# The recurrence of a fused decoder block, taken in pairs of channel tiles

## The edit

The four key tiles are transposed together in step 0, into four PSUM banks, and exponentiated together. Tiles 2 and 3 keep their terms in the buffer of the keys. The logarithms and the exponentials of a pair of tiles follow each other, in steps 2 and 6. The sums get a leading column of zeros, so that `fill` and `quotient` take whole rows and the separate first column goes. The calls of VectorE and TensorE are placed in other steps.

```diff
-        sum_v = sb("sum_v", [P, N], F32)
-        sum_e = sb("sum_e", [P, N], F32)
+        sum_v = sb("sum_v", [P, NB, T + 1], F32)
+        sum_e = sb("sum_e", [P, NB, T + 1], F32)
...
-        now, before = (lambda a: seqs(a)[:, :, 1:T]), (lambda a: seqs(a)[:, :, 0:T - 1])
+        e_of = lambda c_: e_[:, c_, :] if c_ < 2 else kt[:, c_ - 2, :]
+        ev_of = lambda c_: ev[:, c_, :] if c_ < 2 else kt[:, c_, :]
+        KEY_BANKS, OUT_T = (T0, T1, bank(4), bank(5)), (T0, T1, T0, T1)
...
                 def weighted(g, c_):
-                    b = c_ % 2
-                    dve.wait_ge(v_in[b], 16 * (g * 2 + c_ // 2 + 1))
+                    dve.wait_ge(v_in[c_ % 2], 16 * (g * 2 + c_ // 2 + 1))
                     dve.wait_ge(e_ready, g * KH + c_ + 1)
-                    wait(dve, y_ready, g * KH + c_ - 1)
-                    dve.tensor_tensor(ev[:, b, :], e_[:, b, :], vT[:, b, :], ALU.mult).then_inc(ev_ready, 1)
-                    wait(dve, yT, g * KH + c_ - 1)
-                    dve.tensor_scalar(seqs(yt[:, b, :])[:, :, 0:1], seqs(vT[:, b, :])[:, :, 0:1], -1.0, None,
-                                      ALU.mult).then_inc(y_first, 1)
+                    dve.tensor_tensor(ev_of(c_), e_of(c_), vT[:, c_ % 2, :], ALU.mult).then_inc(ev_ready, 1)
...
                 def fill(g, c_):
-                    for total, term in ((sum_e, e_), (sum_v, ev)):
-                        k(dve.scalar_tensor_tensor(now(term[:, b, :]), now(term[:, b, :]), bonus[:, c_:c_ + 1],
-                                                   before(total[:, :]), ALU.mult, ALU.add))
+                    for total, term in ((sum_e, e_of(c_)), (sum_v, ev_of(c_))):
+                        k(dve.scalar_tensor_tensor(seqs(term), seqs(term), bonus[:, c_:c_ + 1], total[:, :, 0:T],
+                                                   ALU.mult, ALU.add))
...
                     for step in range(KI):
-                        if step == 9 and live(w):
-                            add(w, 2)
                         if live(f):
                             hidden(f, step)
                         if live(w):
@@ -1331,33 +1322,33 @@
                                 scan(w, 1)
                             if step == 2:
                                 fill(w, 1)
-                                quotient(w, 0)
+                                weighted(w, 2)
+                                scan(w, 2)
                             if step == 3:
-                                quotient(w, 1)
+                                fill(w, 2)
+                                weighted(w, 3)
                         if step == 3 and live(s):
                             shared_q2T(s)
                         if live(w):
-                            if step == 3:
-                                weighted(w, 2)
                             if step == 4:
-                                scan(w, 2)
-                                add(w, 0)
+                                quotient(w, 0)
+                                quotient(w, 1)
                             if step == 5:
-                                fill(w, 2)
-                                weighted(w, 3)
-                            if step == 6:
                                 scan(w, 3)
-                                add(w, 1)
+                                fill(w, 3)
+                            if step in (6, 7):
+                                add(w, step - 6)
+                            if step == 8:
+                                quotient(w, 2)
+                            if step == 9:
+                                quotient(w, 3)
+                            if step == 10:
+                                add(w, 2)
+                        if step in (5, 6) and live(s):
+                            shared_out(s, 2 * (step - 5))
+                            shared_out(s, 2 * (step - 5) + 1)
+                        if live(n):
                             if step == 7:
-                                fill(w, 3)
-                                quotient(w, 2)
-                            if step == 8:
-                                quotient(w, 3)
-                        if step in (4, 5) and live(s):
-                            shared_out(s, 2 * (step - 4))
-                            shared_out(s, 2 * (step - 4) + 1)
-                        if live(n):
-                            if step == 6:
                                 gain(n)
                             if step == 9:
                                 factors_up(n)
...
-                def inverse(g, c_):
-                    b = c_ % 2
-                    act.wait_ge(filled, (g * KH + c_) * 2 + 2)
-                    wait(act, y_ready, g * KH + c_ - 1)
-                    act.activation(now(inv[:, b, :]), now(e_[:, b, :]), ACT.Ln, scale=lift[:, 0, c_:c_ + 1]).then_inc(logged, 1)
-                    act.wait_ge(logged, g * KH + c_ + 1)
-                    act.activation(now(inv[:, b, :]), now(inv[:, b, :]), ACT.Exp, bias=lift[:, 1, c_:c_ + 1],
-                                   scale=-1.0).then_inc(inv_ready, 1)
+                    act.wait_ge(kT, g * KH + max(c_ + 1, 0 if c_ < 2 else KH))
+                    if c_ < 2:
+                        wait(act, y_ready, (g - 1) * KH + c_ + 1)
+                    act.activation(e_of(c_), KEY_BANKS[c_], ACT.Exp).then_inc(e_ready, 1)
+
+                def inverses(g, pair):
+                    for c_ in pair:
+                        act.wait_ge(filled, (g * KH + c_) * 2 + 2)
+                        wait(act, y_ready, g * KH + c_ - 1)
+                        act.activation(inv[:, c_ % 2, :], e_of(c_), ACT.Ln, scale=lift[:, 0, c_:c_ + 1]).then_inc(logged, 1)
+                    for c_ in pair:
+                        act.wait_ge(logged, g * KH + c_ + 1)
+                        act.activation(inv[:, c_ % 2, :], inv[:, c_ % 2, :], ACT.Exp, bias=lift[:, 1, c_:c_ + 1],
+                                       scale=-1.0).then_inc(inv_ready, 1)
...
                             gate(f, step)
                         if live(w):
                             if step == 0:
-                                exponent(w, 0)
-                                exponent(w, 1)
-                            if step in (1, 2):
-                                inverse(w, step - 1)
-                            if step in (3, 4):
-                                exponent(w, step - 1)
-                            if step in (6, 7):
-                                inverse(w, step - 4)
+                                for c_ in range(KH):
+                                    exponent(w, c_)
+                            if step == 2:
+                                inverses(w, (0, 1))
+                            if step == 6:
+                                inverses(w, (2, 3))
                         if step == 0 and live(s):
                             quantise_hidden(s)
-                        if step == 5 and live(n):
+                        if step == 4 and live(n):
                             for j in range(G):
                                 shared_normalise(n, j)
...
                     else:
-                        pe.wait_ge(e_ready, g * KH + (1 if c_ == 2 else 3))
-                    transposes(T1 if c_ == 1 else T0, lambda j: kt[:, j, c_ * P:(c_ + 1) * P]).then_inc(kT, 1)
+                        wait(pe, out_ready, (g - 1) * G)
+                        pe.wait_ge(s_out, (g + 1) * G)
+                    transposes(KEY_BANKS[c_], lambda j: kt[:, j, c_ * P:(c_ + 1) * P]).then_inc(kT, 1)
...
-                    pe.wait_ge(y_first, g * KH + c_ + 1)
-                    if c_:
-                        pe.wait_ge(added, g * KH + c_)
+                    if c_ < 2:
+                        pe.wait_ge(e_ready, g * KH + c_ + 1)
                     else:
-                        pe.wait_ge(e_ready, g * KH + 2)
-                    transposes(T1, lambda j: yt[:, c_ % 2, j * P:(j + 1) * P]).then_inc(yT, 1)
+                        pe.wait_ge(added, g * KH + c_ - 1)
+                    transposes(OUT_T[c_], lambda j: yt[:, c_ % 2, j * P:(j + 1) * P]).then_inc(yT, 1)
...
@@ -1633,6 +1627,7 @@
                     pe.wait_ge(s_q2, g + 1)
                     wait(pe, out_ready, (g - 2) * G)
                     wait(pe, s_out, g * G)
+                    wait(pe, e_ready, g * KH - 1)
...
                 def shared_down(g, j):
                     pe.wait_ge(s_q2Tr, g + 1)
                     wait(pe, out_ready, (g - 2) * G)
+                    wait(pe, e_ready, g * KH)
                     if j >= 2:
                         pe.wait_ge(s_out, g * G + j - 1)
                     for k in range(KF):
@@ -1656,15 +1652,10 @@
...
                         if live(w):
                             if step == 0:
-                                keys(w, 0)
-                                keys(w, 1)
-                            if step == 2:
-                                keys(w, 2)
```

(50 more changed lines are left out.)

## The computation

```python
x = x + attn(layernorm(x))                 # routed experts + shared expert
x = x + wkv(decay, bonus, k=layernorm(x), v=ctx)
x = x + ffn(layernorm(x))                  # silu(x Wg) * (x Wu), Wd, then divided by its rms

# wkv, per channel, without the running maximum that the reference keeps for range:
#   e[t] = exp(k[t]);  A = B = 0 at the start of each of 16 sequences of 256 tokens
#   y[t] = (A + exp(u) e[t] v[t]) / (B + exp(u) e[t])
#   A = exp(-exp(w)) A + e[t] v[t];  B = exp(-exp(w)) B + e[t]
```

## Where the time went without the edit

| | before |
|---|---|
| median of 3 runs (lowest to highest) | 1307.11 us (1305.47 to 1311.25) |
| the profiled execution: its time, its span | 1309.12 us, 1307.3 us |
| granted TensorE clock, mean over the span | 0.859 |
| TensorE busy | 955.0 us (73%) |
| VectorE busy | 814.8 us (62%) |
| ScalarE busy | 723.5 us (55%) |
| GpSimd busy | 366.1 us (28%) |
| chain that ended last: TensorE, ScalarE, VectorE, issue | 37%, 16%, 11%, 8% |
| table loads ahead of the Silu of `gate` (L1435) | 49, 62.9 us |
| table loads ahead of the logarithm, of the exponential after it (from 560 us on) | 24 and 24, 30.8 us each |

### Its profile

One profiled execution on the slowest core, in us unless ns is written; L12 is line 12 of the kernel. 1 busy time (PEld: TensorE's weight loads), 2 busy tenths in 40 slices (PEclk: granted clock), 3 DMA queues, 4 the chain that ended last, 5 costly groups with the idle time before them and its releaser, 6 DMA issues.

```text
span 1307.3 us, 13732 instructions
## 1 busy us (share of the span) xinstructions
PE 955.0 (73%) x4540; PEld 466.9 (36%) x4540; DVE 814.8 (62%) x1400; ACT 723.5 (55%) x1093; POOL 366.1 (28%) x323
## 2 busy tenths in 40 slices
PE   7901013555142288998998999799799899999997
PEld 3301001333011143443444444344344444444443
DVE  7576036778267967857866876776776676664111
ACT  3463435776346567648647746674864763673220
POOL 1044774541022023322321331232132133221120
PEclk9955556777566588999999899899899989999999
DMA  9232242432512010030002002002000100100000
GB/s 339 109 50 98 101 138 69 129 122 85 181 48 65 16 41 14 27 99 25 7 25 73 1 17 79 3 1 82 17 1 25 41 1 17 49 1 17 17 1 33
DMA packets 46150, 73.93 MB, mean 57 GB/s; under 512 B 13765, under 2 KB 14917, under 8 KB 46080
## 3 DMA queue, kind: packets, MB, share of 16 engines
q1 hardware_dynamic: 38272, 60.41, 13.9%
q0 software_dynamic: 7808, 12.65, 3.6%
HBM read 68.78 MB, written 14.73 MB: 64 GB/s over the span
## 4 chain that ended last, share of the span: by engine, by line
PE 37%; ACT 16%; DVE 11%; issue 8%; POOL 1%; DMA 0%; SPq 0%; ACTq 0%; DVEq 0%; POOLq 0%
PE psum L1610 6%; PE psum L1608 6%; PE psum L1609 6%; PE psum L1592 5%; PE psum L1593 5%; PE psum L1595 4%; ACT L1435 3%; DVE hidden L1229 3%; ACT silu L1435 2%; PE psum L1550 2%; ACT L1421 2%; PE psum L1628 2%; ACT inverse L1421 2%; ACT inverse L1423 2%; PE psum L1648 2%
## 5 line engine op out<-in xcount | busy, mean ns | idle before, releaser
L1592 PE MATMUL psum<-xh,w_gu_h 128*128 128x512 f16 x704 | 273.3, 388 | 23.5 <-DVE hidden L1229 20.4
L1593 PE MATMUL psum<-xlo,w_gu_h 128*128 128x512 f16 x704 | 272.6, 387 | 0.0
L1119 POOL TENSOR_TENSOR hidden_l<-hidden,hidden_h 128x512 f16<-128x512 f32 x88 | 118.8, 1350 | 403.9 <-ACT hidden_h L1439 403.9
L1595 PE MATMUL psum<-xh,w_gu_l 128*128 128x512 f16 x704 | 181.3, 380 | 0.0
L1229 DVE SCALAR_TENSOR_TENSOR hidden<-psum,kd,silu 128x512 f32<-128x512 f32 x88 | 65.9, 749 | 145.1 <-ACT silu L1435 145.0
L1609 PE MATMUL psum<-w_d,hidden_h 128*128 128x512 bf16 x352 | 133.4, 379 | 0.0
L1608 PE MATMUL psum<-w_d,hidden_h 128*128 128x512 f16 x352 | 133.4, 379 | 0.0
L1610 PE MATMUL psum<-w_d,hidden_l 128*128 128x512 f16 x352 | 133.4, 379 | 0.0
L1592 PEld LDWEIGHTS psum<-xh,w_gu_h 128*128 128x128 f16 x704 | 70.2, 100 | 110.6 <-DVE hidden L1229 24.1
L1439 ACT ACTIVATE hidden_h<-hidden 128x512 f16<-128x512 f32 x88 | 55.4, 630 | 97.8 <-DVE hidden L1229 97.8
L1435 ACT ACTIVATE silu<-psum,kd 128x512 f32<-128x512 f32 x88 | 60.2, 684 | 72.2 <-PE psum L1595 71.7
(11 more groups left out here) (280 smaller groups left out, 1880.7 us busy)
## 6 DMA issues: line engine op xcount, KB each, us to landing
arena<-in_x SPq DMA_DIRECT2D x8, 1024.0 KB, 13.3
x_ring<-in_x SPq DMA_DIRECT2D x8, 1024.0 KB, 5.6
vT<-in_ctx SPq DMA_DIRECT2D x32, 256.0 KB, 2.8
out<-hidden SPq DMA_DIRECT2D x32, 256.0 KB, 2.0
set_raw<-in_Wg SPq DMA_DIRECT2D x6, 1024.0 KB, 6.6
slot_rows<-arena SPq DMA_DIRECT2D x8, 768.0 KB, 3.9
set_raw<-in_Wd SPq DMA_DIRECT2D x6, 512.0 KB, 7.5
w_d<-in_Wg SPq DMA_DIRECT2D x2, 1024.0 KB, 9.0
```

The costliest lines, as they stand in the source:

```text
L1119: pool.tensor_tensor(hl[:, j, :], h[:, j % 2, :], hh[:, j, :], ALU.subtract).then_inc(hl_ready, 1)
L1592: pe.matmul(bank(2 * b + n), p.w_gu_h[:, k, a], xh[:, k, :], start=(k == 0), stop=False)
L1593: pe.matmul(bank(2 * b + n), p.w_gu_h[:, k, a], xlo[:, k, :], start=False, stop=False)
L1595: mm = pe.matmul(bank(2 * b + n), p.w_gu_l[:, k, a], xh[:, k, :], start=False, stop=(k == KH - 1))
```

## Measured

The edit cost 4.2% of the run time.

| | before | after |
|---|---|---|
| median (lowest to highest, 4 runs each) | 1307.45 us (1305.47 to 1311.25) | 1362.27 us (1361.49 to 1363.54) |
| span of the profiled execution | 1307.3 us | 1359.7 us |
| ScalarE busy | 723.5 us | 622.2 us |
| VectorE busy | 814.8 us | 808.4 us |

The changed kernel takes 1.0417 times as long (95% interval 1.0398 to 1.0436), 54.8 us more. From the page after: busy time, granted clock in 40 slices, and the chain by engine.

A forecast was written before the change was run, and what follows sets the result against it. TensorE was taken to set the pace, losing time in the gate steps. A loss of 8 us in each of six full rounds, 48 us, less about 4 us each for first and last recurrence, gave net 40 us: 1346 us, range 1318 to 1370.

The forecast's parts named there:

- The new wait: Second half of a round: TensorE's shared products 2 and 3, behind gate 5, await VectorE's moved adds, 6.9 us less 0.4.
- The lower clock: TensorE after the gap before shared products 2 and 3: a stretch at half clock, some 2 us per round.
- The first half gains nothing: Steps up to 4: VectorE's copy of the shared expert's transposes, behind step 3's `fill` and `weighted`, lands where it did; gain nothing.
- The term that was mis-sized: First recurrence and the last, which has no shared part: a gain of about 4 us each.
- The other side: Nine loads, 11.5 us per round, all on the path, hiding the wait: 1275 us; faster by over 0.5% given 0.10.

## Afterwards

### Why the prediction was right

The prediction was 1346 us, 39 us slower, with a range of 1318 to 1370 us; measured were 1362.27 us, 54.8 us slower. The main cause is the one that it named. The change moved VectorE's adds of the shared expert's first two tiles from step 4 to step 5, behind `hidden` 5 and the scans and fills of the fourth channel tile, and left TensorE's third and fourth shared products, which need those adds, behind gate 5. With the adds alone put back where they were, the changed kernel took 1310.6 us, 1.0006 times the kernel before: 51.7 us of the loss hang on that one place. The rest of the change, taken together, cost and gained nothing that shows. With late adds alone put into the kernel before, it took 1341.53 us, 31.6 us more.

- *The new wait.* The prediction summed Silu, `hidden`, four scans, two fills and one add to 6.9 us, less 0.4 for a transpose. The trace has 46.6 us in seven waits, six of 6.8 us in the full rounds, where all three parts overlap, and one of 5.6 us in the first recurrence. The waiting matmuls stand in program order: in one round gate 6 had its input from 862.1 us on and began at 879.36, behind the products that waited until 877.69 us. By this the trace agrees with the Trainium skill, "PSUM — Partial Sum Buffer", section "Engine vs sequencer instructions", which has TensorE's matmuls start and complete in program order.
- *The lower clock.* Some 2 us per round were forecast. From the Silu of gate 5 to that of gate 6 the changed kernel takes 14.94 us in one round (870.46 to 885.40), the one with the adds put back 6.48 us (842.39 to 848.87): 8.46 us, of which 6.83 are the wait. The 1.6 us left are what came with the lower clock: it was granted at 0.62 in that stretch and at 1.00 in the other, and until 880.64 us the changed kernel's matmuls start 0.43 us apart, at the half level, where the others start 0.22 us apart. Divided over the six full rounds the adds cost 51.7 / 6 = 8.6 us; the prediction had 8.
- *The first half gains nothing.* It said that the loads taken out of the first half of a round would not pay, since the copy of the shared expert's transposes, which TensorE's first shared products need, would land where it did. Counted from the start of the round's key normalisation, it starts at 34.9 us before (830.60 - 795.75) and at 35.1 us after (860.74 - 825.68). TensorE's waits for the exponentials and for `hidden` of 54.9 us before became 55.3 us for the copy and 6.6 us for `hidden`. So ScalarE had 95 us less to do, and TensorE still waited as long, now for the copy. That this copy was on the path is shown: with the adds put back and the copy taken ahead of the recurrence's work in step 3, the kernel took 1291.82 us, 18.8 us less than with the adds put back alone. With the changed order on VectorE but TensorE's shared products one step later, so that most of both waits goes, it took 1289.84 us. How much of these 20 us the removed loads give and how much the moved calls alone would give stays open: the kernel before was not run with its own copy moved.
- *The term that was mis-sized.* The prediction let the first recurrence and the last, which has no shared part, gain 4 us each, 8 us in all, and gave no row for it. By the start of ScalarE's normalisations the stretch of the first, from its keys to the feed-forward input, took 53.3 us instead of 54.5, and the whole iteration 71.5 instead of 72.2; the last took 70.9 instead of 72.6. That is 2.4 us in all instead of 8. In the first recurrence ScalarE's loads were hardly on the path: VectorE waited for ScalarE's reciprocals only twice before the change, 1.5 us in all, and not at all after it; and TensorE's wait on the adds grew there too, from 2.5 to 5.6 us. Together with 9.3 us lost per full round (55.6 us over six, by the same starts) instead of 8 it makes up 13 of the 15 us between the 40 us forecast and the 54.8 us measured. Both errors go the same way, so nothing in the forecast came right by cancelling.
- *The other side* was that all nine loads of a round were on the path and hid the new wait, 1275 us. The runs refute it: the wait was not hidden, and with the adds put back the rest of the change, 74 loads fewer in it, moved nothing (1310.6 us against 1309.9 us for the kernel before).

### What to carry to other kernels

Where several pipelines share engines that work in program order, a move on one engine has to be followed to the consumer on the other: here the shared products that waited for an add held up the gate behind them for 6.8 us, though its own input had been there since long before. Before counting work taken off an engine as gain, find what ends last in that stretch with the work gone; here it was a copy of another pipeline that the same reordering had kept where it was. 95 us of table loads taken from an engine that was busy for 55% of the span showed no gain as long as that copy was awaited.

### What the hardware showed besides

VectorE's products of two SBUF operands took 0.69 us in one step and 1.53 us in another. Two `weighted` calls of the changed kernel:

```profile
837.71 0.69 DVE L1173 TENSOR_TENSOR exp_k_v<-exp_k,vT 128x512 f32<-128x512 f32 x1 [2.67 <-ACT exp_k L1410]
...
844.27 1.53 DVE L1173 TENSOR_TENSOR exp_k_v<-exp_k,vT 128x512 f32<-128x512 f32 x1
```

and GpSimd's subtraction beside the second:

```profile
843.54 1.72 POOL L1120 TENSOR_TENSOR hidden_l<-hidden,hidden_h 128x512 f16<-128x512 f32 x1 [6.61 <-ACT hidden_h L1435]
```

The long one begins 0.73 us after the subtraction and ends, at 845.80, 0.54 us after it (845.26). Of the changed kernel's 32 such calls one other took 1.53 us, at 850.40, beside GpSimd's next subtraction (849.66 to 851.38); the other 30 took 0.69 us, and none of them ran beside one. The subtraction too is longer here, 1.72 us against a median of 1.16. The Trainium skill, "SBUF — State Buffer", section "SBUF: two separate sides", has a port pair shared by VectorE and GpSimd, which the one that starts first holds for its whole instruction while the other is blocked, for VectorE's operations with two SBUF inputs among others. These rows agree with it; no run here moved GpSimd's work to test it.

The wait of 3.4 us on `hidden` that the kernel with later shared products has left the granted clock at 1.00 in its window of 8 us and in the next, while the windows with 6.8 and 7.2 us of waiting showed 0.62 and 0.55, and the one with 4.9 us before the change 0.64.
